# Causal linear attention: scores sent group by group across the four heads, and sums over masked scores sent ahead of the products with the states

### What is the reference?

```python
q = elu(x @ Wq + bq) + 1;  k = elu(x @ Wk + bk) + 1;  v = x @ Wv + bv
def step(carry, qkv):                 # one token after the other, per head
    s, z = carry
    q_i, k_i, v_i = qkv
    s = s + einsum('bhd,bhm->bhdm', k_i, v_i)
    z = z + k_i
    qs = einsum('bhd,bhdm->bhm', q_i, s)
    qz = einsum('bhd,bhd->bh', q_i, z)[..., None]
    return (s, z), qs / (qz + 1e-06)
x = x + values @ Wo + bo
```

### What was edited?

The loop over the groups is now outside the loop over the heads in the scores, so that all waits of the heads come first. In the sums, all sums over masked scores of a chunk come first, and then all products with the states, grouped by output bank.

```diff
@@ -1120,14 +1120,16 @@
             def causal_scores(c, heads=range(4)):
 
                 for l in heads:
-                    r = slice(l * HD, (l + 1) * HD)
                     if c == 0:
                         pe.wait_ge((kk_ready, kk_copied)[l % 2], l // 2 + 1)
                     else:
                         pe.wait_ge(a_ready, 4 * (c - 1) + l + 1)
-                    for g in range(C):
+                for g in range(C):
+                    for l in heads:
+                        r = slice(l * HD, (l + 1) * HD)
                         m = pe.matmul(bank[l][:, tokens(g)], kT[r, g, tokens(c)], qT[r, g, tokens(c)], start=True, stop=True)
-                    m.then_inc(a_ps, 1)
+                        if g == C - 1:
+                            m.then_inc(a_ps, 1)
 
             def sums(c):
 
@@ -1140,10 +1142,12 @@
                         for l in range(4):
                             lhs = ones[:, 0:HD] if w is None else w[:, c, (4 * g + l) * HD:(4 * g + l + 1) * HD]
                             m = pe.matmul(bank[b][l * HD:(l + 1) * HD, tokens(g)], lhs, masked[:, c % 2, l, tokens(g)],
-                                          start=True, stop=c == 0)
-                    if c:
-                        for j in range(2):
-                            m = pe.matmul(bank[4 + j][:, tokens(g)], state[:, j, g, :], qT[:, g, tokens(c)], start=False, stop=True)
+                                          start=g == 0, stop=c == 0, skip_group_check=True)
+                if c:
+                    for j in range(2):
+                        for g in range(C):
+                            m = pe.matmul(bank[4 + j][:, tokens(g)], state[:, j, g, :], qT[:, g, tokens(c)],
+                                          start=False, stop=True, skip_group_check=True)
                 m.then_inc(lin_ps, 1)
                 if c < C - 1:
                     for j in range(2):
```

### Where does the old version spend its time?

How to read it: one execution, slowest core, us unless ns; L and a number is a source line. 1 busy time by engine, 2 the same in 40 slices (tenths; PEclk the granted TensorE clock), 3 DMA queues, 4 the chain that set the end, 5 groups by cost and what they waited for, 6 DMA issues and landing times. The chain is left out here.

```text
span 1404.8 us, 19432 instructions
## 1 busy us (share of the span) xinstructions
PE 1360.3 (97%) x7210; PEld 906.8 (65%) x7210; DVE 883.2 (63%) x1361; ACT 702.9 (50%) x1279; POOL 819.6 (58%) x269
## 2 busy tenths in 40 slices
PE   9999999999989999999999999999999995989999
PEld 7778888888855556555555555555555542767787
DVE  5334434343478878787877887887878503666582
ACT  4222222222256667666767676776666783331420
POOL 4000000000039999999999999999999995521351
PEclk9999999999999999999999999999999998989999
DMA  6486665757457988898889889888988664210020
GB/s 234 155 255 201 191 213 182 225 171 235 139 171 191 205 196 204 193 222 185 203 194 211 200 198 203 201 204 195 220 189 193 132 140 177 90 61 1 31 90 30
DMA packets 110704, 243.37 MB, mean 173 GB/s; under 512 B 18016, under 2 KB 51040, under 8 KB 95264
## 3 DMA queue, kind: packets, MB, share of 16 engines
q1 hardware_dynamic: 99392, 160.52, 38.1%
q0 software_dynamic: 11232, 81.79, 29.0%
HBM read 100.17 MB, written 53.61 MB: 109 GB/s over the span
## 5 line engine op out<-in xcount | busy, mean ns | idle before, releaser
L804 POOL TENSOR_TENSOR pool_sum<-prob,pool_sum 128x2048 f32<-128x2048 f32 x141 | 674.8, 4786 | 401.4 <-PE out_ps L716 392.5
L769 DVE TENSOR_REDUCE parts<-pass 128x1 f32<-128x512 f32 x952 | 580.7, 681 | 132.2 <-PE pass L688 130.7
L840 ACT ACTIVATE prob<-score 128x512 f32<-128x512 f32 x868 | 441.8, 616 | 146.7 <-PE score L703 146.7
L703 PE MATMUL score<-qs,keys 97*128 97x512 f32 x993 | 404.5, 411 | 4.0 <-PEq L87 2.4
L688 PE MATMUL pass<-keys,qs 96*128 96x512 f32 x952 | 378.9, 398 | 0.0
L703 PEld LDWEIGHTS score<-qs,keys 97*128 97x128 f32 x993 | 187.8, 189 | 149.7 <-issue 90.7
L716 PE MATMUL out_ps<-prob,vh 128*32 128x512 f32 x1792 | 212.3, 597 | 0.9 <-ACT prob L840 0.9
L688 PEld LDWEIGHTS pass<-keys,qs 96*128 96x128 f32 x952 | 181.5, 191 | 38.6 <-issue 5.5
L247 ACT ACTIVATE khi<-proj,bk_sb 128x512 fp32r<-128x512 f32 x64 | 43.8, 690 | 215.7 <-PE proj L399 214.2
L314 DVE SCALAR_TENSOR_TENSOR klo<-proj,bk_sb,khi 128x512 fp32r<-128x512 f32 x64 | 47.8, 750 | 116.6 <-ACT khi L247 116.6
L716 PEld LDWEIGHTS out_ps<-prob,vh 128*32 128x32 f32 x1792 | 48.4, 109 | 106.7 <-issue 80.8
(11 more groups left out here) (213 smaller groups left out, 1389.7 us busy)
## 6 DMA issues: line engine op xcount, KB each, us to landing
dma_sum<-prob POOLq DMA_DIRECT2D x78, 1024.0 KB, 9.6
keys<-keys_high SPq DMA_DIRECT2D x112, 256.0 KB, 4.7
keys_high<-khi SPq DMA_DIRECT2D x16, 1024.0 KB, 4.4
keys_low<-klo SPq DMA_DIRECT2D x16, 1024.0 KB, 7.8
values<-o_part SPq DMA_DIRECT2D x16, 1024.0 KB, 8.8
vh<-values SPq DMA_DIRECT2D x32, 512.0 KB, 7.5
o_part<-in_ctxT SPq DMA_DIRECT2D x15, 1024.0 KB, 10.9
keys<-keys_low SPq DMA_DIRECT2D x56, 256.0 KB, 4.5
```

The costliest lines, as they stand in the source:

```text
L703: pe.matmul(score_bank(h, k)[:, :], keys[0:KM, u, k * P:(k + 1) * P], qs[0:KM, h % 3, :], start=True, stop=True).then_inc(score_ready, 1)
L769: dve.tensor_reduce(parts[:, n % C, n // C:n // C + 1], pass1[n % UNIT_BANKS][:, :], AX.X, ALU.max).then_inc(part_done, 1)
L804: pool.tensor_tensor(total, four(h, q), total, ALU.add).then_inc(pool_added, 1)
L840: act.activation(one(h, k), score_bank(h, k)[:, :], ACT.Exp, scale=1.0 / math.sqrt(HD)).then_inc(exp_done, 1)
```

### What were the times without the change?

| | |
|---|---|
| median of three runs | 1404.66 us |
| the profiled execution, and its span | 1406.53 us, 1404.8 us |
| PE busy | 1360.3 us (97%) |
| DVE, ACT, POOL busy | 883.2, 702.9, 819.6 us |
| the linear attention's chunks in the trace | about 1249 to 1302 us |

### What was predicted before the run?

The linear attention's gapless chain of waits was taken to bound the kernel, through TensorE's order and VectorE's masks. 1.5 + 1.2 - 0.7 - 0.9, about 1 us saved, gave 1403.2 us, range 1398.8 to 1407.4 us.

### Faster or slower?

Run time stayed within half a per cent, down by 0.2%.

The changed kernel took 1402.82 us (median of 20 runs, 1400.21 to 1408.61), against 1406.15 us (20 runs) for the kernel before, measured beside it. The ratio is 0.998 with a 95% interval of 0.9973 to 0.9988, so 2.8 us faster, by something between 1.7 and 3.8 us. The profiled execution has a span of 1400.8 us.

A forecast was written before the change was run, and what follows sets the result against it.

The forecast's parts named there:

- faster case: Scores: row strips overlap as well as column strips, chunk 0 gains 1 us, about 1400 us; chance of faster 0.19.
- How far the heads overlap: Scores of the linear attention: heads in neighbouring row strips overlap partly, about 60 ns a record instead of 91.
- Chunk 0: Scores and masks at clock 0.50: 5.14 + 0.7 us becomes some 3.4 + 2.5 plus 0.6, 0.7 us lost.
- Chunk 1: Scores and masks: four masks start after some 1.9 us instead of about 0.7; 0.8 to 1.2 us lost.
- Chunks 2 and 3, scores: Three heads sent together: 24 x 31 ns saves 0.75 us in each chunk, 1.5 us in all; head 3 stays.
- Sums: Sums of chunks 1 and 2: three of four switches vanish, 0.6 us saved per chunk, 1.2 us in all.
- Chunk 3's sums give nothing: Sums of chunk 3: no saving, because the chain goes through the reciprocal of 3.36 us and the norm on VectorE.
- The clock: Linear attention: chunk 0 was taken to run at clock 0.50; no fall in the sums was forecast.

### Why the time came out 2.8 us lower, and where the prediction was off

The kernel became 2.8 us faster (ratio 0.998, 0.9973 to 0.9988) for two reasons that add up to more: the scores of different heads now overlap in TensorE, and the sums switch less often between strips and the whole array. A row strip is the 32 rows of the array that one head's 32 partitions use; a column strip is the 32 columns that one head's sums are written to; a record is one of the two trace entries of an f32 product. The shorter scores bring 2.3 us (0.50 in chunk 0, 1.09 in chunk 2, 0.73 in chunk 3). The regrouped sums bring 2.0 us, 1.00 in each of chunks 1 and 2, as measured at the full clock with the sums alone changed. That is 4.3 us in all.

Part of it was taken back by the granted clock. In the changed kernel's profiled execution the sums of chunks 1 and 2 took 5.55 us each, at a mean clock of 0.69, instead of 3.93 us at the full clock: 3.2 us lost. The kernel before lost 1.5 us, in chunk 1 alone (6.43 instead of 4.93 us). 4.3 less the 1.7 us of difference is 2.6 us, which is what the stage shows in the two traces (53.73 to 51.10 us). The mean clock of all runs points the same way, 0.9826 over 20 runs after the change and 0.9837 over 30 runs of the kernel before. That difference would be 1.5 us of a 1405 us span, an estimate that puts all of it on work that counts; the same working gives 3.5 us for the sums alone changed (mean clock 0.9848), where 1.7 us was measured, so it is rough. In the profiled executions, some 3 us of the longer half clock lies ahead of this stage, where both kernels are alike. With fillers, products whose results nobody uses, in TensorE's idle places the changed kernel was 5.8 us faster than before, with both sums at the full clock in 3.9 us and a mean clock of 0.9848.

The forecast was 1403.2 us, the same within 0.3%. Its own terms add up to 1.1 us below the 1404.66 us known then, or 1403.6 us; it took off 1.5. The measured 1402.82 us lies beside it, but the kernel before stood at 1406.15 us in those runs, so the gain was about twice what was forecast. That the time came so near is in part luck: the shortened work was put at about 1 us and was 4.3, while the clock's 1.7 us and the 1.5 us by which the kernel before had moved were not in the sum. What happened to the work is what the forecast had set aside as its faster case, in which the row strips overlap as well as the column strips, with about 1400 us. Point by point:

- **How far the heads overlap.** The forecast took 60 ns for a score's record, between the 91 ns of head after head and the 36 ns of column strips, and gave the weight load of 128 columns as the reason. Measured: 46 ns with three heads, 36 ns with four. In the middle of a burst the overlap is complete: three or four heads' records start 7 ns apart and the next round 112 ns later, as one head's records do alone. The load of a neighbouring strip did not hold the others up. The Trainium skill, page "TensorE: Matmul & The Clock Gate", Part 3 on packing small matmuls, says that small products placed in different tiles of the array run concurrently; this trace agrees, with 2.19 us going to 1.10 us. With the waits gathered but the heads sent one after the other, the scores still took 2.19 us and the kernel was 2.4 us slower than before, so the interleaving is the cause of the shorter scores. Strip and PSUM bank change together there, and no run separates them.
- **Chunk 0.** This is the step that failed in sign. The forecast had 0.7 us lost, because all masks come after the last score. Chunk 0 gained 0.5 us (6.56 to 6.06 us): the scores, at half clock, fell from 5.14 to 2.10 us, where the forecast had 3.4, and that is more than the three extra masks of VectorE (1.8 us) and the 0.8 us of waiting for the last copy of the keys.
- **Chunk 1.** The forecast had 0.8 to 1.2 us lost; it stayed at 3.75 us. VectorE could start its four masks 1.14 us after the first score with all four heads interleaved, and 1.12 us after it when only the first head had been waited for. The forecast had put 1.9 and 0.7.
- **Chunks 2 and 3, scores.** The forecast was 0.75 us each. Measured: 1.09 us in chunk 2. In chunk 3 only 0.73 us of it came through, since VectorE is busy with the states and the norm ahead of the masks and the addition that head 3 waits for.
- **Sums.** The forecast was 0.6 us in each of chunks 1 and 2, from three switches saved, at 0.19 us. With the sums alone changed and the full clock, a chunk took 3.93 us instead of 4.93. Before, each of four groups went to the strips' products and on to the whole array, seven switches; now there is one. Six saved at 1.0/6 = 0.17 us each: the price was nearly right, the count was half. The edit also groups the products with the states by bank and moves them away from the sums that they add to; no run separates that from the switches. The Trainium skill, page "TensorEngine Tiling (Array Packing)", Key Properties, says that a change of tiling mode drains TensorE; the trace agrees in that a change costs time, 0.17 us by this count.
- **Chunk 3's sums give nothing**: right. From head 3's score to the next transposes both kernels take 9.06 and 9.05 us, through the reciprocal of 3.35 us and the norm.
- **The clock**, of which the forecast spoke only for chunk 0. In the profiled executions chunk 2's sums went from 4.93 us at clock 1.00 to 5.55 us at 0.69, although the work in them had become shorter. With the scores alone changed, two falls took 3.0 us in the profiled execution and the kernel stayed as it was (0.9998, 0.9987 to 1.0009). With fillers ahead of them in the changed kernel the two sums ran at clock 1.00.

What stays open is what decides where the clock falls. Each kernel has one profiled execution, and the place is not fixed by the kernel: in chunk 1's sums the clock fell in the kernel before and stayed full with the sums alone changed, though the two send the same products in the same order up to there. So it is not shown that the shorter scores cost clock. With the scores alone changed the mean clock was 0.9828 (12 runs) against 0.9837 before, a difference within the scatter of the runs. With fillers in both, the new scores with the old sums were 2.0 us faster than the old scores (interval 0.6 to 3.4); without fillers they brought 0.3 us (1.8 faster to 1.3 slower). The two intervals overlap, so that fillers make the difference is likely and not settled.

### What carries over to other kernels?

When small products of 32 rows of contraction run one strip at a time, put the strips side by side. Here each head had its own PSUM bank, before and after; strips that share one were not tried. Group the products by how they use the array, and count switches in both directions. Where TensorE waits for others between such bursts, the clock may fall in the burst behind, so do not book a saving read from rows at the full clock as a saving of the kernel; look at the granted clock of the stretch before and after, in more than one execution if you can.

### What did the runs show of the hardware?

- Four row strips with 128 columns of weights each overlap as well as four column strips with 32 columns each. At the full clock a round of four records comes every 112 ns, the pace of one strip alone, and the whole burst takes 36 ns a record, against 91 ns head after head. The 64 records of the grouped column strips take 1.95 us, 30 ns each.
- One switch between strips' products and products of the whole array costs about 0.17 us at the full clock (six switches, 1.0 us), if all of the gain of the regrouping is put on the switches.
- The clock fell to half for a few us in places that were busy when it fell, after TensorE had waited for masks and additions: from about 1276.9 to 1280.3 us in the changed kernel, right behind idle times of 0.78 and 0.88 us. The kernel before and the one with the sums alone changed have the same idle times at that place, 0.79 and 0.88 us, and there the clock stayed full. Products whose results nobody uses, put into such waits, made kernels faster: 1.8 us for the kernel before (0.4 to 3.2), and 2.9 us for the changed one by the two ratios (an estimate from their intervals: 0.8 to 5).
